# Two score groups at the head of each image's attention, and layer 1 query features in 32-row tiles, in a three-part image kernel

**Profiler page.** The page is one execution under the profiler, slowest core; times in us unless marked ns, Lnnn a source line. Parts: engine busy times, 40 slices in busy tenths (PEclk is TensorE's granted clock), DMA queues, the critical chain, the costliest instruction groups (busy, mean ns, idle before and its releaser), DMA issues. The chain is left out here.

```text
span 1671.3 us, 26215 instructions
## 1 busy us (share of the span) xinstructions
PE 1383.5 (83%) x9156; PEld 789.1 (47%) x9156; DVE 1193.4 (71%) x1970; ACT 928.8 (56%) x1234; POOL 59.8 (4%) x61
## 2 busy tenths in 40 slices
PE   4899999898999899999999999989999998311235
PEld 3436653565347533763376336643565355211124
DVE  4698759865887598757986698669866984577512
ACT  3684758475856585657756774668475855100002
POOL 1000000000000000000000000000000000000430
PEclk9899989998999999999999999999998999655557
DMA  4502450047004700372045303440146003300339
GB/s 138 127 1 64 111 158 1 31 110 191 1 26 105 176 26 26 77 163 68 1 102 122 109 1 86 111 136 1 51 111 170 1 1 77 119 0 0 139 67 361
DMA packets 62258, 140.59 MB, mean 84 GB/s; under 512 B 12816, under 2 KB 33040, under 8 KB 62096
## 3 DMA queue, kind: packets, MB, share of 16 engines
q1 hardware_dynamic: 52624, 106.88, 25.4%
q0 software_dynamic: 9472, 31.72, 5.8%
HBM read 35.80 MB, written 27.00 MB: 38 GB/s over the span
## 5 line engine op out<-in xcount | busy, mean ns | idle before, releaser
L811 ACT ACTIVATE probs<-ps 128x1024 f32<-128x1024 f32 x512 | 491.1, 1034 | 105.5 <-PE ps L488 99.6
L1150 DVE TENSOR_TENSOR dacc<-dacc,probs 128x1024 f32<-128x1024 f32 x320 | 368.8, 1217 | 2.1 <-ACT probs L811 2.1
L488 PE MATMUL ps<-q_st,k_st 97*128 97x512 f32 x1024 | 327.6, 444 | 22.8 <-DMA q_st<-probs 14.5
L488 PEld LDWEIGHTS ps<-q_st,k_st 97*128 97x128 f32 x1024 | 180.8, 197 | 258.4 <-ACT probs L811 179.3
L520 PE MATMUL ps<-probs,v_sb 128*32 128x512 f32 x2048 | 278.8, 617 | 0.0
L1119 DVE RECIPROCAL rec<-ps 128x512 f32<-128x512 f32 x32 | 107.4, 3357 | 56.8 <-PE ps L502 56.8
L1469 ACT ACTIVATE t_out<-rps 128x512 f32<-128x512 f32 x16 | 8.9, 595 | 218.4 <-PE rps L1457 194.3
L1147 DVE TENSOR_TENSOR dacc<-probs 128x1024 f32<-128x1024 f32 x64 | 73.8, 1195 | 36.6 <-ACT probs L811 19.7
L520 PEld LDWEIGHTS ps<-probs,v_sb 128*32 128x32 f32 x2048 | 44.4, 109 | 103.2 <-issue 78.8
L388 PE MATMUL ps<-xn_hi,w_hi 128*128 128x512 f32 x256 | 82.6, 404 | 8.9 <-DVE xn_lo L1062 8.3
L526 PE MATMUL ps<-h_sb,wp_sb 128*128 128x512 f32 x128 | 73.1, 712 | 18.5 <-DVE h_sb L1126 18.5
(11 more groups left out here) (212 smaller groups left out, 2082.9 us busy)
## 6 DMA issues: line engine op xcount, KB each, us to landing
q_st<-hi SPq DMA_DIRECT2D x256, 128.0 KB, 2.3
k_st<-hi SPq DMA_DIRECT2D x128, 128.0 KB, 2.3
q_st<-lo SPq DMA_DIRECT2D x128, 128.0 KB, 2.4
probs<-in_x POOLq DMA_DIRECT2D x8, 1024.0 KB, 5.5
k_st<-lo SPq DMA_DIRECT2D x64, 128.0 KB, 2.3
t_sb<-in_x POOLq DMA_DIRECT2D x8, 1024.0 KB, 5.3
t_rows<-t_tok SPq DMA_DIRECT2D x8, 1024.0 KB, 5.7
ln_rows<-t_sb SPq DMA_DIRECT2D x8, 1024.0 KB, 7.1
```

The costliest lines, as they stand in the source:

```text
L488: mm = pe.matmul(ps[:, 2 * (n % BANKS) + i, :], k_st[0:STACK + 1, h, kt * P:kt * P + P], q_st[0:STACK + 1, h, half * HALF:half * HALF + HA ...
L811: act.activation(probs[:, n % RING, :], two_banks(2 * (n % BANKS)), ACT.Exp, scale=QK_SCALE).then_inc(exp_done, 1)
L1150: ins = dve.tensor_tensor(acc, acc, probs[:, n % RING, :], ALU.add)
```

**Starting point.**

| | before |
|---|---|
| time, median of 3 | 1677.92 us (1675.86 to 1686.04) |
| profiled execution, its own time | 1672.99 us |
| its span | 1671.3 us |
| PE busy | 1383.5 us (83%) |
| DVE busy | 1193.4 us (71%) |
| ACT busy | 928.8 us (56%) |
| granted TensorE clock, mean | 0.906 |

**Computes.**

```python
# part 0: attention over positions, 8 heads of 32 channels
xn = group_norm(xf); qkv = einsum('oc,bct->bot', qkv_w, xn) + qkv_b
weight = softmax(einsum('bct,bcs->bts', q * scale, k * scale))
h = einsum('bts,bcs->bct', weight, v)
x = xf + einsum('oc,bct->bot', proj_w, h) + proj_b
# part 1: linear attention with 128 exponential features a head
t = to_tokens(x); q, k, v = split(layernorm(t) @ Wqkv.T)
q_prime = exp(einsum('bhnd,fd->bhnf', q * 32 ** -0.5, proj))
k_prime = exp(einsum('bhnd,fd->bhnf', k, proj))
D = einsum('bhnf,bhf->bhn', q_prime, k_prime.sum(axis=2))
out = einsum('bhnf,bhfd->bhnd', q_prime, einsum('bhmf,bhmd->bhfd', k_prime, v)) / (D + 1e-6)
t = t + out @ Wout.T + bout
# part 2: gates = layernorm(t) @ gate_w, Sinkhorn, top-k tokens an expert, experts, combine
```

**Change tried.** Scores 0 and 1 of an image and their exponentials (`begin`) now come before the previous image's token transposes and gates, and score 2 between those transposes and the gate products. The row of maxima is a transfer of zeros made at the end of attention, written over only where the bound isn't met. Layer 1 query features read `hi` and `lo` directly on tiles of 32 rows, three accumulated products for two heads at a time, with no stacked copy. The value tiles 2 and 3 of the next image go to other banks, the lengths of tiles 2 and 3 go ahead of the last output products, VectorE normalises five token tiles and ScalarE three (before: four and four), and the image loops of all engines are written out (TensorE's was before). `gates_to_tokens` uses bank 7.

```diff
-STORES = 3 * 16
+STORES = 2 * 16
 TILES = ((("k", 0), ("q", 0), ("k", 1), ("q", 1)),
          (("k", 0), ("k", 1), ("q", 0), ("q", 1)))
 SAFE_LENGTH = 50.0 / QK_SCALE
 MAIN_STEPS = 40
 GN_STEPS = 14
 WO_BANKS = 4, 6, 5, 7
+V_BANKS = 0, 1, 4, 6
+NORM_DVE = 5
 SECOND_HALF = (2, 6), (3, 7), (0, 4), (1, 5)
-SECOND_ORDER = {j: n for n, (j, _) in enumerate(SECOND_HALF)}
...
-        pst_q = sb("pst_q", [STACK, NF], F32R)
+        pj_hi = sb("pj_hi", [P, NF], F32R)
+        pj_lo = sb("pj_lo", [P, NF], F32R)
...
-            with engine.Fori(0, B - 1) as it:
+            for it in range(B - 1):
...
-                pool.wait_ge(stored, it * STORES + STORES)
+                pool.wait_ge(gate_done, it + 1)
+                pool.wait_ge(ln_stored, it * 16 + 16)
                 pool.dma_start(t_sb[:], x_rows[bass.ds(it, 1)].rearrange("o p k n -> p (o k) n")).then_inc(x_again, 16)
 
+            row = q_st[STACK:STACK + 1, :, :].rearrange("o h (q n) -> o (h q) n", n=P).bitcast(F32)
+
             def row_of_maxima(it):
-                pool.wait_ge(neg_mx_ready, it + 1)
-                pool.sem_inc(x_turn, 1)
-                pool.dma_start(q_st[STACK:STACK + 1, :, :].rearrange("o h (q n) -> o (h q) n", n=P).bitcast(F32),
-                               neg_mx.bitcast(F32)).then_inc(max_row, 16)
-
-            with pool.Fori(0, B - 1) as it:
+                pool.wait_ge(no_max_ready, it + 1)
+                pool.sem_inc(no_max_seen, 1)
+                skip = pool.value_load(no_max[0:1, 0:1], min_val=0, max_val=1)
+                with pool.If(skip == 0):
+                    pool.wait_ge(zero_row, it * 16 + 16)
+                    pool.wait_ge(neg_mx_ready, it + 1)
+                    pool.dma_start(row, neg_mx.bitcast(F32)).then_inc(max_row, 16)
+                with pool.Else():
+                    pool.sem_inc(max_row, 16)
+
+            pool.memset(neg_mx.bitcast(F32), 0.0).then_inc(zeros_ready, 1)
+            pool.wait_ge(zeros_ready, 1)
+            pool.dma_start(zeros, neg_mx.bitcast(F32)).then_inc(zeros_out, 16)
+            pool.wait_ge(zeros_out, 16)
+            pool.dma_start(row, zeros).then_inc(zero_row, 16)
+            for it in range(B - 1):
                 row_of_maxima(it)
                 for_residual(it)
 
                 pool.wait_ge(h_done, it * UNITS + UNITS)
+                pool.dma_start(row, zeros).then_inc(zero_row, 16)
                 pool.dma_start(x_sb, x_rows[bass.ds(it + 1, 1)].rearrange("o p k n -> p (o k) n")).then_inc(x_in, 16)
             row_of_maxima(B - 1)
...
             def back(it, ahead):
-                for j in (2, 3):
-                    stack(it, 1, j)
                 if ahead:
-                    stack(it + 1, 0, 0)
-
-                    sp.wait_ge(qf_mm, it * 2 * H + 2 * H)
-                    sp.sem_inc(q_stack_free, 1)
-                    for j in (1, 2, 3):
-                        stack(it + 1, 0, j)
+                    front(it + 1)
                 sp.wait_ge(t3_done, it * 4 + 4)
...
             def front_end(ia):
                 project_v(0, 1, 1)
-                project_v(0, 3, 2)
-                lengths(ia, 2)
-                lengths(ia, 3)
-                pe.wait_ge(v_done[0], ia * 4 + 1)
-                project_v(0, 0, 3)
                 pe.wait_ge(bound_ready, ia + 1)
                 pe.matmul(ps[:, 2, P:P + 1], ones, in_bound[:, 0:1], start=True, stop=True).then_inc(bound_mm, 1)
+                for pair in (2, 3):
+                    if ia:
+                        pe.wait_ge(t3_done, ia * 4 + pair - 4 - 1)
+                    project_v(0, V_BANKS[pair], pair)
...
-            def back(it, ahead):
+            def begin(it):
+                pe.wait_ge(zero_row, it * 16 + 16)
                 pe.wait_ge(no_max_ready, it + 1)
                 pe.sem_inc(no_max_seen, 1)
                 skip = pe.value_load(no_max[0:1, 0:1], min_val=0, max_val=1)
                 with pe.If(skip == 0):
                     pe.wait_ge(v_done[0], it * 4 + 4)
                     row_maxima(it)
+                    pe.wait_ge(max_row, it * 16 + 16)
                 with pe.Else():
                     pe.sem_inc(max_mm, H * TT)
                     pe.sem_inc(max_t_mm, 1)
-                pe.wait_ge(max_row, it * 16 + 16)
-
-                pe.wait_ge(v_done[0], it * 4 + 4)
+
+                pe.wait_ge(v_done[0], it * 4 + 2)
                 score(it, 0)
                 score(it, 1)
-                if it:
-                    gates_to_tokens(it - 1)
-
-                pe.wait_ge(gate_done, it + 1)
-                score(it, 2)
+
+            def norm_to_gates(it, ahead):
+                if ahead:
+                    pe.wait_ge(v_done[0], it * 4 + 8)
+                pe.wait_ge(t3_done, it * 4 + 4)
+                pe.wait_ge(ln_done[1], it + 1)
+                pe.wait_ge(ln_act, it + 1)
+                for kc in range(KC):
+                    for tt in range(TT):
+                        mm = pe.transpose(ps[:, 4 + 2 * kc + tt // 4, (tt % 4) * P:(tt % 4) * P + P],
+                                          ln_tok[:, tt, kc * P:kc * P + P], ident)
+                    mm.then_inc(ln_t_mm[1], 1)
+                if ahead:
+                    pe.wait_ge(yn_ready, it * 2 + 1)
+                    score(it + 1, 2)
+                pe.wait_ge(yn_ready, it * 2 + 2)
+                for kc in range(KC):
+                    for j in range(G):
+                        mm = pe.matmul(ps[D * j:D * j + D, 7, 0:T // G], gw_sb[:, kc, :],
+                                       yn[:, kc, T // G * j:T // G * j + T // G], start=kc == 0, stop=kc == KC - 1,
+                                       tile_position=(0, D * j))
+                mm.then_inc(gate_mm, 1)
+
+            def back(it, ahead):
+                if it == 0:
+                    pe.wait_ge(v_done[0], it * 4 + 4)
+                    score(it, 2)
                 for n in range(0, NS, 2):
                     for m in (n + 3, n + 4):
                         if m < NS:
                             score(it, m)
                     values(it, n)
+                    if n == 0 and it:
+                        gates_to_tokens(it - 1)
...
                 def query_features(n):
                     u, j = divmod(n, G)
                     half, g = divmod(u, HG)
                     if n >= 2:
-                        pe.wait_ge(qf_done, it * 2 * H + n - 1)
-                    pe.matmul(ps[:, n % 2, :], pst_q[:, :], q_st[0:STACK, G * g + j, half * HALF:half * HALF + HALF],
-                              start=True, stop=True).then_inc(qf_mm, 1)
+                        pe.wait_ge(qf_done, it * 2 * H + n - 1 + 1)
+                    for i, (left, right) in enumerate(((pj_hi, hi), (pj_lo, hi), (pj_hi, lo))):
+                        for m in (n, n + 1):
+                            rows = slice(D * (m % G), D * (m % G) + D)
+                            mm = pe.matmul(ps[:, m % 2, :], left[rows, :],
+                                           right[rows, HG + g, half * HALF:half * HALF + HALF],
+                                           start=i == 0, stop=i == 2)
+                    mm.then_inc(qf_mm, 2)
...
+                    if ahead and tt == TT - 3:
+                        lengths(it + 1, 2)
+                        lengths(it + 1, 3)
                 if ahead:
                     front_end(it + 1)
-
-                pe.wait_ge(t3_done, it * 4 + 4)
-                pe.wait_ge(ln_done[1], it + 1)
-                pe.wait_ge(ln_act, it + 1)
-                for kc in range(KC):
-                    for tt in range(TT):
-                        mm = pe.transpose(ps[:, 4 + 2 * kc + tt // 4, (tt % 4) * P:(tt % 4) * P + P],
-                                          ln_tok[:, tt, kc * P:kc * P + P], ident)
-                    mm.then_inc(ln_t_mm[1], 1)
-
-                for kc in range(KC):
-                    pe.wait_ge(yn_ready, it * 2 + kc + 1)
-                    for j in range(G):
-                        mm = pe.matmul(ps[D * j:D * j + D, 5, 0:T // G], gw_sb[:, kc, :],
-                                       yn[:, kc, T // G * j:T // G * j + T // G], start=kc == 0, stop=kc == KC - 1,
-                                       tile_position=(0, D * j))
-                mm.then_inc(gate_mm, 1)
+                    begin(it + 1)
+                norm_to_gates(it, ahead)
 
             front(0)
+            begin(0)
...
+            def exponential(it, n):
+                act.wait_ge(score_mm, it * NS + n + 1)
+                if n >= RING:
+                    act.wait_ge(pv_mm, it * (NS // 2) + (n - RING) // 2 + 1)
+                    act.wait_ge(dacc_done, it * UNITS * SUMS + sums_past(n - RING))
+                act.activation(probs[:, n % RING, :], two_banks(2 * (n % BANKS)), ACT.Exp,
+                               scale=QK_SCALE).then_inc(exp_done, 1)
+
+            def begin(it):
+                exponential(it, 0)
+                exponential(it, 1)
...
+                if ahead:
```

(86 more changed lines are left out.)

7 lines of the change are left out of this document (1 added, 6 removed).

**Forecast.** TensorE was taken to bound the kernel where the change acts, idle at the head of each image. The sum 1677.9 - 38 - 2.5 + 15 - 3 - 3.5 gave about 1646 us, range 1620 to 1670.

**Outcome.** The edit saved 1.2% of the run time.

The changed kernel took 1657.8 us (median of 4 runs, 1657.44 to 1658.68) against 1677.45 us before (median of 4, 1675.86 to 1686.04): a ratio of 0.988, 95% interval 0.9857 to 0.9903. The profiled execution took 1658.68 us, its span is 1656.9 us. The starts of the first values products of two images lie 174.5 us apart on average before (the 175.7 us given ahead is too much) and 172.0 us after.

What follows compares the result with a forecast made beforehand.

Steps and rivals of the forecast that it cites:

- faster by over 1%: Outcome case for the whole kernel's time, given a chance of 0.77; within 1% had 0.18, slower by over 1% 0.05.
- The size of the head's gain: Last value projection to first values product: 4 to 7 us less at each of seven heads, 38 us in all.
- The start of the kernel: At the first image's head: 2 or 3 us less, counted as 2.5 in the sum.
- The loops: Written-out loops spare register and branch work on ScalarE and VectorE, mostly hidden: 0 to 6 us gained, counted as 3.
- The clock: Fewer idle gaps may hold TensorE's clock up: 0 to 8 us gained, counted as 3.5.
- The query features: Layer 1, 32-row tiles side by side: a pair takes 0.7 us instead of 0.47, costing 15 us in eight images.
- Tiles that don't overlap: Rival in the query features, no chance of its own: a pair takes 1.4 us, 60 us in all, ending about 1700.

**Why the prediction was right, and which of its steps missed.**

The prediction was 1646 us with a range of 1620 to 1670, faster by over 1% as the likeliest case. The kernel took 1657.8 us, 1.2% less than before: inside the range, at the edge of that case, with 20 us gained where 32 were forecast.

**The main cause.** The gain comes from the head of each image. From the last value projection to the first values product it took 14.07 us before and 8.95 after, 35.8 us over seven heads. The new query features pull the other way, 29 us in the traces: with the stacked queries put back the changed kernel took 1635.95 us, 21.9 us less. What is left of the gain needs two parts of the change at once. With the scores put behind the gates again the kernel took 1679.4 us, with the image loops put back 1678.8 us, both as slow as before; with the loops written out and nothing else, 1678.4 us. Both of the first two carry the cost of the new features: with these alone the kernel before took 1691.2 us, so either part without the other, with what else was changed, still gave about 12.

**The size of the head's gain: right.** The prediction took the maxima row's transfer and the scores out of the chain and gave 4 to 7 us a head, 38 us in all; 35.8 were measured. Its parts: with the scores behind the gates the head took 12.09 us, so 3.1 us of 5.1 are the scores and exponentials that now run under the token normalisation. Another 1.5 us or so are stack transfers that stood before the row of maxima (12.56 us with the query features alone changed). That leaves about 0.5 us for the early row itself with the other banks and the split of the normalisation, which no run took apart; so the scores' place counts for more and the row for less than the prediction's account of the head suggests. With the scores ahead, those transfers matter little: with stacked queries put back the heads took 9.08 us in the mean, five of seven 7.9 to 8.1. The other two took 12.08 and 11.65, each with a stop of 2 us on TensorE whose cause is open.

**The start of the kernel: 2.5 us were priced, 1.7 came.** The first values product came 4.6 us earlier, and the first attention stretch took 2.9 us longer, 1.7 us net. The list of waits names one for a stack transfer, in microseconds, times, longest:

```profile
PE ps L503 <- DMA q_st<-lo: 2.0, 1, 2.0
```

A first image that starts earlier meets transfers that aren't done; from 62 to 72 us the clock was 0.83 behind it. That link I only read from the trace.

**The loops: wrong, by kind.** The prediction called the written-out loops mostly hidden, 0 to 6 us. With the scores ahead they are worth 21 us; alone, in the kernel before, nothing that can be measured. With a loop, VectorE issues its first sum 2.7 to 3.0 us after the gates' copy with nothing to wait for that the profile shows. Before, that sum stood 2.37 us behind ScalarE's exponentials even without a loop, and the longer gap with the loops (up to 6.2 us) didn't lengthen the attention stretch. Now the exponentials are done early, ScalarE fills its ring of six and waits 2.5 to 3.0 us for that sum, and TensorE waits in turn: six attention stretches of 79.6 us instead of 76.25, 20 us. About 2.5 us of each is the stall, seen in images 2 to 4, where the clock stayed at 1.00; in images 5 to 7 the clock fell behind it, to 0.52 for 5 us in the worst, and added 1.7 us on average. The loops of VectorE, ScalarE and SyncE were put back in one run, so that it is VectorE's is read from this chain and not tested alone. The page shows the loops in the instruction queue q14, 82 packets before and 40 after, 81 with the loops put back. The Trainium skill, "Runtime: NRT & Kernel Launch", section "Instruction fetch mechanics", says that a taken branch to code outside the two pages at hand makes the engine fetch before it can go on; the packets and the gap at the loop's end agree with it. I didn't test the fetch itself. The number was helped by luck here: with the loops priced at 3 us, the same sum gives 1649 us for the change without them written out, and that kernel took 1678.8.

**The clock: the term was right.** The prediction gave fewer idle gaps 0 to 8 us of a better clock and counted 3.5. In the first 10 us of an image's attention the granted clock was 0.86 to 0.92 before and 1.00 after, and the attention stretches of images 2 to 8 fell from 77.07 to 76.25 us, 5.8 us in seven.

**The query features: right mechanism, wrong size.** The prediction let the 32-row tiles run side by side and priced a pair of heads at 0.7 us instead of 0.47, 1.9 us an image, 15 us in all. They do run side by side, but the stretch grew by 3.0 us in each of seven images and 8.1 us in the last, 29 us. This is the term that puts the sum 12 us under the measured time. Before, a pair and the next projection on the timeline:

```profile
367.73 0.74 PE L660 MATMUL ps<-q_st,pst_q 96*128 96x512 f32 x2
368.30 0.63 PE L388 MATMUL ps<-xn_hi,w_hi 128*128 128x512 f32 x2
...
369.75 0.99 PE L660 MATMUL ps<-q_st,pst_q 96*128 96x512 f32 x2
```

and after:

```profile
358.39 0.50 PE L701 MATMUL ps<-hi,pj_hi 32*128 32x512 f32 x2
358.73 0.39 PE L701 MATMUL ps<-hi,pj_lo 32*128 32x512 f32 x2
358.95 0.40 PE L701 MATMUL ps<-lo,pj_hi 32*128 32x512 f32 x2
359.28 0.72 PE L402 MATMUL ps<-xn_hi,w_hi 128*128 128x512 f32 x2
...
360.90 0.50 PE L701 MATMUL ps<-hi,pj_hi 32*128 32x512 f32 x2
```

A pair takes 0.89 us where it took 0.57. The middle pass costs 0.22 us, as priced; the first costs 0.34 and the last 0.33, about 0.1 us more each, where the small tiles begin and where they end. The projection behind the pair grew too, from 1.45 us to 1.62: its first products are followed by the next after 0.57 us instead of 0.47. Over the eight pairs of this image the features grew by 2.2 us (4.98 to 7.19), near the 1.9 that were priced, as some pairs had waited for ScalarE before; the projections between them added about 1 us, which the prediction left out. The Trainium skill, "TensorE: Matmul & The Clock Gate", section "Part 3: Packing small matmuls — row/col tiling", says that matmuls on different row groups run at the same time; the 0.89 us for six products agree, since six on 128 rows would take 1.4.

**The last image: left out.** It has no next projections to keep TensorE busy, and the granted clock fell to 0.52 and 0.82 in windows of 5 us where the kernel before had 1.00. The attend products of a unit took, after,

```profile
1381.77 3.39 PE L713 MATMUL ps<-probs 128*32 128x512 f32 x16
```

against, before,

```profile
1402.73 1.92 PE L670 MATMUL ps<-probs 128*32 128x512 f32 x16
```

With four idle products behind each pair in that image alone the clock stayed at 1.00 and the stretch fell from 30.14 to 27.21 us. So about 2.9 of the 8.1 us are clock, or more, as the idle products take time of their own. Both figures are from single traces: the stretch took 28.4 to 30.1 us in the other kernels with these features, and 24.1 with the stacked queries put back, where it was 22.06 before.

**Tiles that don't overlap: didn't happen.** They would have cost 60 us; the pair's 0.89 us rule it out.

**What to carry to other kernels.**

A gain at a stage's head needs every engine to be ready for the work that now comes early: look at what each engine does there that a wait hides today, loop ends above all. Writing out the loops was worth nothing by itself and 20 us once the scores came early. Price the parts of a bundle one by one, as the part that helps (36 us here) can carry one that costs (29 us). And price a small tiled product with its first and last pass, not with the middle one, and look at the products behind it.

**What the hardware showed that I had not expected.**

The queue order of the six feature products didn't matter. With the three of one head queued before the three of the other the kernel took 1657.51 us and the stretch 31.26, against 31.25 with the heads in turn, and the trace draws the same pairs together, two products each from 360.49, 360.83 and 361.06 us. The section of the Trainium skill's "TensorE: Matmul & The Clock Gate" named above also says that matmuls start and end in program order; the trace of this run doesn't show it so, but a matmul's end is modelled there, and I don't settle it.

A short stall cost the clock in some images and not in others. With the image loops of ScalarE, VectorE and SyncE put back in the changed kernel, TensorE waited 1.3 to 1.6 us and then 0.4 us at the same place of six images. In three the clock stayed at 1.00 and the attention stretch took 2.5 us more than without the stall. In the other three it fell, to 0.80 and 0.52 in two neighbouring windows of 5 us in the worst, and that stretch took 5.2 us more (81.41 against 76.25), about twice the stall. What decides between the two the traces don't show.
